# Gated cross-attention: batches skewed by one, and the softmax of batches 1 to 3 transposed off TensorE

## The diff under test

The batch loops are unrolled, and the work of two batches is interleaved: TensorE now runs xw and scores of batch b+1, then gate_c and context of batch b, then gate_x and attend_ctx of batch b+1. For this xt_hi and xt_lo get two buffers (the second first holds the split of the gate weights).

In batches 1 to 3 TensorE no longer transposes the probabilities. VectorE transposes each tile in 32x32 blocks (flip); SyncE stores the flipped blocks of two tiles to a DRAM buffer with four DMAs, one for each 32 partitions, and loads them back with one DMA in the order that completes the transpose; the splits then read that copy (moved) in SBUF and not PSUM. flipped and moved lie in the memory of the raw gate weights. Batch 0 still uses TensorE's transposes, now with gate_x of tile 3 between the two pairs and attend_ctx directly after the second.

Smaller parts: W_mem is loaded by SyncE between x and the gate weights, and not by ScalarE; the first products do all of xw's parts of a k ahead of the gate's; ten warm-up matmuls and not eight; VectorE makes the remainders of the second half of the gate weights and GpSimd those of batch 0's ctxt; in the last batch tile 2's rows are scaled by ScalarE.

```diff
+        raw_then_blocks = sb("raw_then_blocks", [P, 2 * KD * D])
+        wgt_raw = raw_then_blocks[:, :].rearrange("p (k d) -> p k d", d=D)
+        flipped = raw_then_blocks[:, 0:TN * M].rearrange("p (h c t s i) -> p h c t s i", h=TN // PAIR, c=QN, t=PAIR, i=Q)
+        moved = raw_then_blocks[:, KD * D:KD * D + TN * M].rearrange("p (h q t s i) -> p h q t s i",
+                                                                     h=TN // PAIR, q=QN, t=PAIR, i=Q)
...
+        xt_hi, xt_lo = hi_lo("xt", [P, 2, KD, N])
...
+        wg2_hi, wg2_lo = xt_hi[:, 1, :, :], xt_lo[:, 1, :, :]
...
+        blocks = nc.dram_tensor("blocks", [TN // PAIR, QN, Q, QN, PAIR * KM * Q], F32, kind="Internal").ap()
...
+            def store_blocks(b, h):
+                sp.wait_ge(flip_done, TN * (b - 1) + PAIR * (h + 1))
+                if b > 1:
+                    sp.wait_ge(moved_loaded[h], 16 * (b - 1))
+                for q in range(QN):
+                    sp.dma_start(blocks[h, :, :, q, :].rearrange("c j r -> j c r"),
+                                 flipped[q * Q:(q + 1) * Q, h].rearrange("j c t s i -> j c (t s i)"))\
+                        .then_inc(blocks_stored[h], 16)
+
+            def load_moved(b, h):
+                sp.wait_ge(blocks_stored[h], 16 * QN * b)
+                sp.wait_ge(pt_ready, TN * b)
+                sp.dma_start(moved[:, h].rearrange("p q t s i -> p (q t s i)"),
+                             blocks[h].rearrange("c j q r -> (c j) (q r)")).then_inc(moved_loaded[h], 16)
...
+                sp.dma_start(wm_raw[:, k, :], w_mem[:, k, :]).then_inc(wm_loaded[k], 16)
                 sp.dma_start(wgt_raw[:, k, :], w_gate_t[:, k, :]).then_inc(wg1_loaded[k], 16)
...
+            load_ctxt(0)
+            load_ctx(0)
+            load_xt(1)
...
+            for b in range(B - 1):
+                if b + 2 < B:
+                    load_ctx(b + 2)
+                if b + 3 < B:
+                    load_xt(b + 3)
+                for h in range(TN // PAIR):
+                    store_blocks(b + 1, h)
+                for h in range(TN // PAIR):
+                    load_moved(b + 1, h)
+                for n in range(TN):
+                    sp.wait_ge(rows_done, TN * b + n + 1)
+                    sp.dma_start(out[b, n * P:(n + 1) * P, :], rows[:, n, :]).then_inc(stored[n], 16)
+                if b + 3 < B:
+                    load_ctxt(b + 3)
+                load_rows(b + 1)
...
+            remainders_of_ctxt(0)
+            remainders_of_ctx(0)
+            pool.wait_ge(consts_done, 2)
+            remainders_of_xt(1)
+            remainders_of_ctxt(1)
+            for b in range(B - 1):
+                remainders_of_ctx(b + 1)
+                if b + 2 < B:
+                    remainders_of_xt(b + 2)
+                finish_rows(b)
+                if b + 2 < B:
+                    remainders_of_ctxt(b + 2)
...
+            def pt_first_part(b, n):
+                act.wait_ge(moved_loaded[n // PAIR], 16 * b)
+                nc.scalar.activation(in_tile_order(pt_hi, n), moved[:, n // PAIR, :, n % PAIR], ACT.Copy)\
+                    .then_inc(pt_hi_done, 1)
...
+            wgm_first_part(1)
+            xt_first_parts(1, range(KD))
+            for n in range(TN):
+                pt_first_part_from_bank(n)
+            act.wait_ge(wmt_loaded, 16)
+            for e in range(KE):
+                nc.scalar.activation(wmt_hi[:, e, :], wmt_raw[:, e, :], ACT.Copy, scale=0.5)\
+                    .then_inc(wmt_hi_done, 1)
+            ctxt_first_parts(1)
+
+            for b in range(B - 1):
+                c_first_parts(b)
+                ctx_first_parts(b + 1)
+                xw_first_part(b + 1, 0)
+                if b + 2 < B:
+                    xt_first_parts(b + 2, range(3))
+                xw_first_part(b + 1, 1)
+                if b + 2 < B:
+                    xt_first_parts(b + 2, range(3, KD))
+                for n in range(TN):
+                    exponentials(b + 1, n)
+                tanh(b, 0)
+                tanh(b, 1)
+                square(b, 0)
+                tanh(b, 2)
+                square(b, 1)
+                tanh(b, 3)
+                square(b, 2)
+                pt_first_part(b + 1, 0)
+                pt_first_part(b + 1, 1)
+                square(b, 3)
+                pt_first_part(b + 1, 2)
+                pt_first_part(b + 1, 3)
+                if b + 2 < B:
+                    ctxt_first_parts(b + 2)
...
+                if b > 0:
+                    pe.wait_ge(v_done, TN * (b - 1) + 2)
+                pe.wait_ge(ctx_ready, KM * (b + 1))
                 pe.wait_ge(pt_ready, TN * (b + 1))
...
+            def context(b, n, e):
                 ns = slice(n * P, (n + 1) * P)
-                if first and i == 0:
+                if b == 0 and n == 0:
                     pe.wait_ge(wmt_ready, e + 1)
+                if e == 0:
+                    pe.wait_ge(exp_done, TN * (b + 1) + n + 1)
+                last = product(context_bank[n][:, :], ct_hi[:, e, ns], ct_lo[:, e, ns],
+                               wmt_hi[:, e, :], wmt_lo[:, e, :], e == 0, e == KE - 1)
+                if e == KE - 1:
+                    last.then_inc(context_done, 1)
...
+            gate_weights(0)
+            all_scores(0)
+            gate_weights(1)
+            gate_x(0, 2)
+            pe.wait_ge(ident_done, 1)
+            transposes(0, 0)
+            transposes(0, 1)
+            gate_x(0, 3)
+            transposes(0, 2)
+            transposes(0, 3)
+            attend_ctx(0)
+
+            for b in range(B - 1):
+                xw(b + 1)
+                all_scores(b + 1)
+                for n in range(2):
+                    for e in range(KE):
+                        gate_c(b, n, e)
+                for n in range(2):
+                    for e in range(KE):
+                        context(b, n, e)
+                    for e in range(KE):
+                        gate_c(b, n + 2, e)
+                for n in range(2, TN):
+                    for e in range(KE):
+                        context(b, n, e)
+                for n in range(TN if b + 1 < B - 1 else TN - 1):
+                    gate_x(b + 1, n)
+                attend_ctx(b + 1)
+
+            b = B - 1
+            for n in range(3):
+                gate_c(b, n, 0)
+            for n in range(3):
+                gate_c(b, n, 1)
+                for e in range(KE):
+                    last_context(b, n, e)
+            gate_x(b, 3)
+            for e in range(KE):
+                gate_c(b, 3, e)
+            for i in range(3, len(LAST_PIECES)):
+                for e in range(KE):
+                    last_context(b, i, e)
...
+            def flip(b, n):
+                h = n // PAIR
+                dve.wait_ge(prob_ready, TN * b + n + 1)
+                if b > 1:
+                    dve.wait_ge(blocks_stored[h], 16 * QN * (b - 1))
+                nc.vector.transpose(flipped[:, h, :, n % PAIR].rearrange("p c s i -> p s c i"),
+                                    prob[:, n, :].rearrange("p (s c j) -> p s c j", s=KM, c=QN))\
+                    .then_inc(flip_done, 1)
...
+            def pt_remainder(b, n):
+                dve.wait_ge(pt_hi_done, TN * b + n + 1)
+                remainder(in_tile_order(pt_lo, n), moved[:, n // PAIR, :, n % PAIR], in_tile_order(pt_hi, n), pt_ready)
...
+            for b in range(B - 1):
+                for e in range(KE):
+                    ct_remainder(b, e)
+                for e in range(KE):
+                    xw_remainder(b + 1, e)
+                row_max(b + 1, 0)
+                row_max(b + 1, 1)
+                row_max(b + 1, 2)
+                normalise(b + 1, 0)
+                row_max(b + 1, 3)
+                flip(b + 1, 0)
+                normalise(b + 1, 1)
+                flip(b + 1, 1)
+                normalise(b + 1, 2)
+                flip(b + 1, 2)
+                normalise(b + 1, 3)
+                flip(b + 1, 3)
+                if b == 0:
+                    dve.wait_ge(bias_loaded, 16)
+                    dve.wait_ge(normw_loaded, 16)
+                gate_sum(b, 0)
+                gate_sum(b, 1)
+                gated_context(b, 0)
+                gate_sum(b, 2)
+                gated_context(b, 1)
+                gate_sum(b, 3)
+                gated_context(b, 2)
+                gated_context(b, 3)
+                fuse(b, 3)
+                scaled_rows(b, 0)
+                pt_remainder(b + 1, 0)
+                pt_remainder(b + 1, 1)
+                scaled_rows(b, 1)
+                scaled_rows(b, 2)
+                scaled_rows(b, 3)
+                pt_remainder(b + 1, 2)
+                pt_remainder(b + 1, 3)
```

More of the change, by code:

```diff
@@ L116, in bass_gated_cross_attention @@
         wgm_bank = [gate[2], gate[3]]
-        context_bank = [work[0], work[1], work[2], work[3], work[1]]
-        wm_loaded = [sem(f"wm_loaded{i}") for i in range(3)]
+        context_bank = [work[2], work[3], work[0], work[1]]
```

(197 more changed lines are left out.)

207 lines of the change are left out of this document (57 added, 150 removed).

## The program it belongs to

```python
# x: (4, 512, 512), ctx: (4, 512, 256), float32
memory_proj = einsum('bme,de->bmd', ctx, W_mem)
scores = einsum('bnd,bmd->bnm', x, memory_proj) / sqrt(512)
attn = softmax(scores, axis=-1)
memory_context = einsum('bnm,bmd->bnd', attn, memory_proj)
gate_input = concatenate([x, memory_context], axis=-1)
gate = sigmoid(einsum('bnf,df->bnd', gate_input, W_gate) + b_gate)
fused = x + gate * memory_context
out = rmsnorm(fused) * norm_w          # over the last axis
```

## The kernel as it stood

| | before |
|---|---|
| time, median of 3 (lowest to highest) | 181.65 us (181.27 to 182.57) |
| the profiled execution's own time | 181.65 us |
| its span in the profile | 179.9 us |
| PE busy | 170.8 us (95%) |
| DVE / ACT / POOL busy | 91.5 / 79.2 / 71.4 us |
| PE's share of the chain that ended last | 87% |
| mean granted TensorE clock | 0.987 |
| DMA | 20.54 MB, mean 114 GB/s |

### Its profile

One profiled execution on the slowest core, in us unless ns is written; L12 is line 12 of the kernel. 1 busy time (PEld: TensorE's weight loads), 2 busy tenths in 40 slices (PEclk: granted clock), 3 DMA queues, 4 the chain that ended last, 5 costly groups with the idle time before them and its releaser, 6 DMA issues.

```text
span 179.9 us, 2310 instructions
## 1 busy us (share of the span) xinstructions
PE 170.8 (95%) x774; PEld 139.8 (78%) x774; DVE 91.5 (51%) x157; ACT 79.2 (44%) x164; POOL 71.4 (40%) x82
## 2 busy tenths in 40 slices
PE   7699999999999999999999999999999999999960
PEld 2478888888888888888888888888888888888850
DVE  0594676533478265403668175312667275134873
ACT  2486545484254144463453154463453155022541
POOL 1009700079886000098695000198694000002842
PEclk9879999999999999999999999999999999999998
DMA  5999980000004296000004494000005520000033
GB/s 100 346 416 404 405 314 1 0 0 0 2 4 161 95 398 281 0 4 0 0 0 175 152 414 192 0 0 0 0 5 190 180 96 0 0 0 2 0 117 117
DMA packets 8456, 20.54 MB, mean 114 GB/s; under 512 B 769, under 2 KB 1281, under 8 KB 8065
## 3 DMA queue, kind: packets, MB, share of 16 engines
q1 hardware_dynamic: 7872, 19.79, 29.3%
q10 hardware_dynamic: 576, 0.66, 1.1%
HBM read 16.25 MB, written 4.19 MB: 114 GB/s over the span
## 4 chain that ended last, share of the span: by engine, by line
PE 87%; DMA 3%; DVE 3%; POOL 3%; ACT 2%; issue 1%; POOLq 1%; SPq 0%; DVEq 0%; ACTq 0%
PE work L446 14%; PE work L444 14%; PE work L445 14%; PE gate L446 11%; PE gate L444 11%; PE gate L445 11%; PE work L528 4%; DMA wgt_raw<-w_gate_t_dram 3%; POOL rows L262 1%; PE gate L484 1%; PE work L478 1%; PE gate L489 1%; PE gate L468 1%; PE work L473 1%; DVE v L698 1%; ACT z L355 1%
## 5 line engine op out<-in xcount | busy, mean ns | idle before, releaser
L262 POOL TENSOR_TENSOR rows<-v,rows 128x512 f32<-128x512 f32 x12 | 15.5, 1293 | 33.3 <-DVE v L698 33.1
L244 POOL TENSOR_TENSOR ctxt_lo<-ctxt_raw,ctxt_hi 128x512 fp32r<-128x512 f32 x6 | 7.9, 1332 | 51.6 <-ACT ctxt_hi L345 51.6
L444 PE MATMUL gate<-wg_hi,xt_hi 128*128 128x512 f32 x56 | 22.5, 401 | 0.0
L446 PE MATMUL gate<-wg_hi,xt_lo 128*128 128x512 f32 x56 | 21.9, 391 | 0.0
L445 PE MATMUL gate<-wg_lo,xt_hi 128*128 128x512 f32 x56 | 21.8, 389 | 0.0
L381 ACT ACTIVATE prob<-work,neg_max 128x512 f32<-128x512 f32 x16 | 11.0, 688 | 21.1 <-DVE neg_max L677 21.1
L355 ACT ACTIVATE z<-z 128x512 f32<-128x512 f32 (+1 forms) x17 | 10.2, 608 | 21.5 <-DVE z L690 21.5
L652 DVE TENSOR_TENSOR ct_lo<-work,ct_hi 128x512 fp32r<-128x512 f32 x8 | 5.5, 692 | 25.0 <-ACT ct_hi L399 25.0
L677 DVE TENSOR_REDUCE neg_max<-work 128x1 f32<-128x512 f32 x16 | 11.1, 692 | 11.6 <-PE work L446 10.9
L652 DVE TENSOR_TENSOR pt_lo<-work,pt_hi 128x512 fp32r<-128x512 f32 x16 | 10.2, 685 | 11.6 <-ACT pt_hi L387 11.6
L698 DVE SCALAR_TENSOR_TENSOR v<-z,work 128x512 f32<-128x512 f32 (+1 forms) x17 | 11.2, 656 | 8.9 <-ACT z L355 8.7
(11 more groups left out here) (92 smaller groups left out, 393.4 us busy)
## 6 DMA issues: line engine op xcount, KB each, us to landing
rows<-x_dram SPq DMA_DIRECT2D x4, 1024.0 KB, 5.2
out_dram<-rows SPq DMA_DIRECT2D x15, 256.0 KB, 2.0
xt_raw<-x_t_dram SPq DMA_DIRECT2D x3, 1024.0 KB, 6.9
ctxt_raw<-ctx_t_dram SPq DMA_DIRECT2D x4, 512.0 KB, 7.4
ctx_raw<-ctx_dram SPq DMA_DIRECT2D x4, 512.0 KB, 8.2
xt_raw<-x_t_dram SPq DMA_DIRECT2D x4, 256.0 KB, 6.3
wgt_raw<-w_gate_t_dram SPq DMA_DIRECT2D x4, 256.0 KB, 6.6
wgt_raw<-w_gate_t_dram SPq DMA_DIRECT2D x2, 512.0 KB, 7.5
```

The costliest lines, as they stand in the source:

```text
L244: nc.gpsimd.tensor_tensor(lo, raw, hi.bitcast(F32), ALU.subtract).then_inc(ready, slices)
L262: nc.gpsimd.tensor_tensor(rows[:, n, cols], v[:, n % 2, cols], rows[:, n, cols], ALU.add)\
L444: nc.tensor.matmul(bank, w_hi, m_hi, start=start, stop=False)
L446: return nc.tensor.matmul(bank, w_lo, m_hi, start=False, stop=stop)
```

## Forecast, written ahead of the run

TensorE, busy throughout 30 to 165 us, was taken to bound the kernel where the change acts. 181.65 - 5.2 (transposes) + 2 (batch 0) + 0.5 (waiting) - 0.3 (tail) = 178.7 us; predicted 178.6 us, range 175.0 to 183.0.

## On the chip

The edit saved 3.1% of the run time.

| | before | after |
|---|---|---|
| time, median | 181.46 us (181.04 to 182.57) | 175.97 us (175.82 to 176.14) |
| ratio of the mean times | | 0.9688 (95% interval 0.9643 to 0.9734) |
| span in the profile | 179.9 us | 174.0 us |
| first matmul of the gate weights' product (end of the first products) | 19.36 us | 16.90 us |
| last matmul starts | 173.45 us | 167.42 us |

The gate weights' product is that of W_gate's second half with W_mem, made once at the start. TensorE's records are 46 fewer: 48 transposes less and two warm-up matmuls more.

What follows compares the result with a forecast made beforehand.

Steps and rivals of the forecast that it cites:

- The transposes: TensorE, batches 1 to 3: 16 transposes fewer in each, 3 x 2 x 0.87 = 5.2 us off the time.
- The exposed splits of batch 0: Batch 0, last transposes directly ahead of the context product: one ScalarE split, two VectorE ones and hand-overs exposed, about 2 us.
- The DRAM round trip: Later batches, moved probabilities: tight against TensorE's 96 matmuls (21.8 us; 84, 19.1 us, in the last); 0.5 us waiting in all.
- The chain from the last score matmul to the last remainder: Later batches: maxima to block transposes about 6 us, store 2.0 to 3, load near 7, splits about 3; some 18.5 us.
- The start: Kernel start, a stretch at half clock: changed order of loads and first products may move it 1 us either way.
- The tail: End of the kernel: barely changes, perhaps 0.3 us shorter.
- The forecast's way to end slower: Three batches: round trip some 3 us late in each, each pause costing another 1 us by halved clock; 190.7 us.

## Review

### Why the prediction was right, and where its size was off

**The main cause.** The gain comes from 48 transposes of 128x128 taken off TensorE, which had no idle time from 30 us to the end of its work. With TensorE's transposes put back, and the order of batches and the start left as changed, the kernel took 181.81 us, 5.84 us more than the changed kernel's 175.97 us and 0.6 us more than the kernel before (181.24 us beside it). The start of the kernel gave 2.2 us more, and a new wait in batch 0 took 1.7 us away. These three make 6.3 us where 5.5 us were measured, since the 5.84 us hold more than the transposes: with them back the tail was 0.4 us longer, and some 0.2 us lay in other matmuls.

**The transposes (5.2 us forecast): right.** Between the same two matmuls the trace shows 5.47 us more with them than without, and no other wait there; six groups of eight at 0.87 us each are 5.2 us of it. VectorE's block transposes, 0.71 us each, made TensorE wait nowhere: VectorE is busy 56% of the span. The Trainium skill ("VectorE: DVE Perf Modes", The three transpose paths) says that VectorE transposes only blocks of 32x32, so that something else must move the blocks; here it is the store and the load through DRAM. The Trainium skill ("VectorE: DVE Perf Modes", Rules for kernel authors) advises TensorE for a 128x128 transpose where a result in PSUM will do. In this kernel, which TensorE bounds, the runs differ from that advice: the longer way was the faster one by 5.8 us.

**The exposed splits of batch 0 (2 us forecast): right.** TensorE waited 1.67 us. With the x part of the gate moved behind the last transposes, as in the kernel before, the wait was gone and the time fell by 1.66 us to 174.31 us. The skewed order needed only one of its fillers moved.

**The DRAM round trip (0.5 us of waiting forecast, 12 us feared): never late.** The chain from the last score matmul to the last remainder had been put at 18.5 us, of it 6 us up to the last block transpose, 2 to 3 us for the store, near 7 us for the load and 3 us for the splits. It took 18.0 us in batch 2 (91.3 to 109.34 us) and in batch 3 (129.4 to 147.43 us), while TensorE came to need it after 21.8 and 19.0 us. The slack of 1.0 us in the last batch is all there is. That the sum came out is in part luck, since two of its terms were off against each other. In the last batch 5.4 us passed to the end of the last block transpose (134.84 us), 4.8 us from there to the issue of the second load (139.7 us), 4.4 us to the first split of its data (144.08 us) and 3.4 us to the end of the last remainder. The store's part was about twice its price: the four stores of a pair are issued one after another, until 137.4 us here, and the load waits for the last to land. The load was cheaper than the 1 MB load that it was priced by. What ends the chain is VectorE's order and not the load: in the last batch ScalarE used the second load's data from 144.08 us on, and the remainders waited until 146.14 us behind three scalings of rows.

**The start (no gain in the sum, "1 us either way"): this is the step that was mis-sized.** It brought 2.46 us in the trace, and the changed kernel with its old start put back (eight warm-up matmuls, W_mem on ScalarE's queue, the old order of the first products) took 178.18 us, 2.2 us more than with the new one. The row that was quoted for it, 6 matmuls in 2 us at a granted clock of 0.50, was read as what a pause may cost and not as 2 us that were being lost and could come back. The 48 first matmuls took 13.5 us before (5.87 to 19.36 us) and 11.4 us after (5.53 to 16.90 us); at the 0.23 us of the body they would take 11.0. An estimate from the timelines: ten matmuls of the kernel before took 3.9 us from 7.73 to 11.61 us where 2.3 us would do, so slow matmuls made 1.6 of the 2.5 us too many, and the pauses most of the rest. Of the three parts, the two more warm-up matmuls are worth nothing with the new loads and order (176.00 us with eight); what brings it is the loads and the order of the products together. With W_mem on a second queue x's first quarter was split from 5.30 us on and not from 4.75 us. The Trainium skill ("DMA: Bandwidth & Descriptors", Issuing engines are not separate DMA queues) says that DMAs of different engines run on the same 16 engines and interleave; the 0.55 us agree with it.

**The tail (0.3 us shorter forecast): it is 0.13 us longer.** By terms of the span: -5.2 (transposes) + 1.7 (batch 0) - 2.5 (start) + 0.1 (tail) = -5.9 us, as measured.

**What stays open.** How much of the start belongs to the queue and how much to the order: no kernel put back the order alone. Two kernels lay between the new start and the old one: eight warm-ups with W_mem's old queue, and the old queue and order with ten warm-ups. Their four times seem to fall in two groups each: 176.24 and 176.35 us against 177.41 and 177.93 us, and 176.57 and 177.01 us against 178.39 and 178.89 us. Their profiled executions are of the shorter groups and show no stretch of slow matmuls; in them the gate weights' product starts 0.35 and 0.78 us later than with the change. That the longer executions had such a stretch, as the old start's profiled one had, would fit but was not seen. What starts the stretch is open too.

### What to carry to other kernels

Where TensorE is busy throughout, as here, work that moves to another engine can come off the time at TensorE's price (48 transposes, 5.2 us), even by a way that takes far longer, if enough matmuls stand between its start and its use: count both in microseconds first (18.0 us against 19.0 us here). When products are reordered to fill one wait, look at what each filler covered before; here one moved filler cost 1.7 us in one batch. A slow stretch at the start that the profile already shows is a gain to be priced, and should be looked for in the loads and the order of the first products before warm-up work is added.

### What the runs showed of the hardware that had not been expected

TensorE's matmuls can leave at the pace of the lower of its two levels (1.2 GHz) while the granted clock in the profile reads 1.00: with the old start put back, 6 matmuls left in the 2 us from 8 to 10 us, as many as in the kernel before with a recorded clock of 0.50, and 10 left with the new start. In that stretch two matmuls took 0.81 to 0.85 us with the old start put back and 0.85 us in the kernel before, against 0.46 us with the new start. The pace of the matmuls is the surer reading here. The Trainium skill warns, in "TensorE: Matmul & The Clock Gate" (Seeing it yourself), that the clock's records have been unreliable; these rows agree.

A pause of TensorE does not always bring slow matmuls, and they come without one. Pauses of 1.15 and 0.58 us (the kernel before) and of 1.30 us (old start put back) were followed by them for 3 to 4 us. A pause of 1.48 us at the same place (eight warm-ups and W_mem's loads put back) was not, nor was one of 1.67 us in batch 0, after which the matmuls left every 0.23 us from the second on. With batch 0's wait covered TensorE did not pause between the warm-ups and the first product, and yet its first four matmuls took 1.8 us. The forecast's way to end slower had charged each pause in the body with 1 us more, from the start's rows; the one pause that came there cost nothing beyond itself.
